# W and x sorted in SBUF before plain transposes, U turned by VectorE, batch 2 turned into PSUM

## The chip, the cores and the metric

The kernel runs on one core of a Trainium2 chip. The metric is device time in microseconds (us), the median of three runs: 279.19 us before the change. The core has five engines with queues of their own: PE (TensorE, whose weight loads are listed as PEld), DVE (VectorE), ACT (ScalarE), POOL (GpSimd) and SP (SyncE, which here only issues DMA). PE writes to PSUM alone, eight banks of 128x512 floats; POOL cannot reach PSUM. Semaphores order everything across engines, and each engine runs its own list in order.

## The reference

Two conditional layers with a residual each, on x of 16 batches of 512 rows (tokens) by 512 channels, in fp32:

```python
U = (mu @ W_dec + b_dec).reshape(B, 513, 30)        # mu is 16x256, W_dec 256x15390
param = einsum('bik,kj->bij', U, V)                 # rank 30
x = x + einsum('bsd,bde->bse', x, param[:, :-1]) + param[:, -1][:, None]
styles = w @ (affine_w * gain).T + affine_b         # w is the same 16x256
dcoefs = rsqrt(sum((weight * styles)**2) + 1e-8)
y = einsum('blc,oc->blo', x * styles, weight) * dcoefs
x = x + clip(y + bias, -256, 256)
```

The first layer is never formed as 512x512 matrices: h = U^T x is 30 by 512 per batch and V^T h is added to x ("rank update"). The second is one 512x512x512 product per batch with a weight that all batches share.

## The kernel before, in words

All arithmetic is on x turned to channels by tokens, four channel tiles `c` of 128 channels and 512 tokens. A channel tile holds channels a*128 + c*32 + j for a = 0..3 and j = 0..31, so that VectorE's transpose, which turns 32x32 blocks, can turn a block of x in place; the same order is used for W, V and U.

The main product is done in three passes (high by high, high by low, low by high part) with 128x512 matmuls, 12 per tile of 128 outputs: `main_tile`, lines 858 to 860. Four tiles make a batch. Batches 2 to 15 are the steady part (`step`, one per batch). `next_h` (line 806) makes h of a coming batch, ACT and DVE split it into high and low halves (`stack_h`), `add_rank` (line 829) adds V^T h to x in PSUM (`xt_ps`, four banks), then ACT (`split_one`) and DVE (`split_x1`) make the two halves `xm_hi`, `xm_lo` that the tiles read.

Batches 0 and 1 are "early": their tiles (`early_tile`) are computed from plain x, before U is known, to fill PE while W_dec (15.7 MB in 8 chunks of two halves, `load_dec`, three buffers `dec`) comes from memory. `make_u(q)` (line 798) multiplies a chunk as soon as both halves have landed, ACT copies the result to `u_rows` (`keep_rows`). The rank updates of batches 0 and 1 are done late, inside the steady part.

Ahead of the early tiles PE turns W, then x of batch 0, each by 64 matmuls against the identity (`turn_rows`, line 774) in which each reads a 128x32 strip, so that the channel order comes out right; x of batch 1 is turned likewise between chunks. U is turned by 30 PE transposes (`turn_u`, line 888) between the pieces of early tile (1,2), after all 8 chunks, and DVE adds the bias into `u_all` (line 609, 8 instructions). x of batch 2 is loaded in 512-byte runs (`load_x`), turned by DVE (`turn_x`, line 505) into SBUF and copied by ACT into PSUM (`copy_xt`).

Order on each engine is the order in which the code is written. DMA of W goes out on ACT's queue, affine_w, x and W_dec on SP's.

Of the kernel before, what the change touches and what calls it, by code (L numbers as in the profile page):

```python
# [7 lines left out]
ALU = mybir.AluOpType  # L8
# [6 lines left out]
def build(nc, x, cond, w_dec, b_dec, v_mat, weight, bias, affine_w, affine_b, out):  # L15
# [15 lines left out]
    KB = 4  # L31
    U_BANKS = -(-K // KB)
# [11 lines left out]
    with ctx:  # L44
# [6 lines left out]
        def sem(name):  # L51
# [33 lines left out]

        w_rows = z_blocks[0][:, :, :].rearrange("p (t n) k -> p t (n k)", t=NT)
        early_rows = [buf[:, :, :].rearrange("p (t n) k -> p t (n k)", t=NT) for buf in x_blocks]
        v_raw = z_blocks[1][:, 0:4, :].rearrange("p n k -> p (n k)")
# [8 lines left out]
                 for buf in dec]  # L97
        xt = [slots[n][:, 0:CT, :] for n in range(2)]
        late_y = [[slots[0][:, CT + t, :] for t in range(3)] + [slots[1][:, CT, :]],
                  [slots[2][:, t, :] for t in range(NT)]]  # L100
        late_x1 = slots[2][:, NT, :]
# [8 lines left out]
        turn_ps = (*y_ps, r_ps)  # L110
# [39 lines left out]
        last_row_kept = sem("last_row_kept")  # L150
        v_ordered = sem("v_ordered")
# [84 lines left out]
        def _(eng):  # L236
# [15 lines left out]
            for q in range(CHUNKS):  # L252
                load_dec(q)
                if q == 3:
                    eng.dma_start(early_rows[1], early_v[1]).then_inc(x_loaded[1], 16)

            eng.wait_ge(dec_loaded[(CHUNKS - 2) % DEC_BUFS][MT - 1], 16 * ((CHUNKS - 2) // DEC_BUFS + 1))
            load_x(EARLY)
            eng.wait_ge(xt_turned, CT * 2)
# [34 lines left out]
        def _(eng):  # L294
# [38 lines left out]
            def keep_early_y(e, t):  # L333
                if e == 0 and t == 0:
                    eng.wait_ge(d_ready, 1)
                if e == 1 and t == 0:
                    eng.wait_ge(u_made, 6)
# [45 lines left out]
            square_w(2)  # L383
            square_w(3)
# [5 lines left out]
            for c in range(1, CT):  # L390
                split_early_x(0, c)
            keep_rows(0)
# [20 lines left out]
            keep_rows(4)  # L413
            for c in range(CT):
                split_early_x(1, c)
            keep_rows(5)
            keep_early_y(1, 0)
            eng.wait_ge(va_done, 1)
            for e in range(EARLY):
# [3 lines left out]
                last.then_inc(va_hi_done, 1)  # L423
            keep_rows(6)
            keep_early_y(1, 1)
            keep_rows(7)
            copy_xt(EARLY, 0)
            keep_early_y(1, 2)
            copy_xt(EARLY, 2)
            stack_h(EARLY)  # L430

            def keep_x1(b, c0):
                n = b - EARLY
                eng.wait_ge(x1_done, CT * n + c0 + 2)
                if n >= 2:
                    eng.wait_ge(z_ready, NT * (n - 2) + c0 + 2)
# [10 lines left out]
            stack_h(EARLY + 1)  # L447

            def step(b, last=False):
                if not last:  # L450
                    for c0 in range(0, CT, 2):
                        copy_xt(b + 1, c0)
                if b > EARLY:
                    scale_y(b - 1, 3)
                scale_y(b, 0)
                if b == EARLY:
                    scale_y(b, 1)
# [28 lines left out]
        def _(eng):  # L486
# [52 lines left out]

            eng.wait_ge(small_kept, 1)  # L540
# [50 lines left out]
            last.then_inc(vt_lo_done, 1)  # L591
            keep_early_x(1, 0)
# [3 lines left out]
            split_early_x(1, CT - 1)  # L596
            for e in range(EARLY):
                eng.wait_ge(va_hi_done, e + 1)
                eng.tensor_tensor(va_stat[e][group1, :], h_ps[e * GR:(e + 1) * GR, :],
                                  va_stat[e][group1, :].bitcast(fp32), ALU.subtract).then_inc(va_ready, 1)  # L600
            for c in range(CT):
                turn_x(EARLY, c)

            eng.wait_ge(u_zeroed, 1)
            eng.wait_ge(bdec_loaded, 16 * QUADS)
            for n, k0 in enumerate(range(0, K, KB)):
                ranks = min(KB, K - k0)
                eng.wait_ge(u_turned, n + 1)
                eng.tensor_tensor(  # L609
# [404 lines left out]
```

## Time and profile before

| what | value |
|---|---|
| median of 3 runs | 279.19 us (278.45 to 279.49) |
| profiled execution | 279.45 us, of which the span from first to last instruction is 277.7 us |
| PE busy | 256.0 us (92%) |
| DVE, ACT, POOL busy | 177.0, 187.6, 119.5 us (64%, 68%, 43%) |
| chain that ended last | PE 78%, DMA 12%, DVE 3%, ACT 2% |
| first steady tile, tile 0 of batch 2, starts at | 79.88 us |

The table is read from the end back: from the first steady tile on, PE is the engine that is busy without a break up to the last tiles of batch 15. Ahead of it, in the first 80 us, PE, the transfers of W, W_dec and x, and short pieces of ACT and DVE take turns in the chain.

### The profile page before, as it was taken

What the parts mean: (1) busy time and instruction counts of PE and PEld (TensorE: products, weight loads), DVE (VectorE), ACT (ScalarE), POOL (GpSimd) and SP (SyncE); (2) the same over time, 40 slices, a digit from 0 to 9 for tenths busy, and PEclk for the clock granted to TensorE, in tenths of its full rate; (3) what the DMA queues carried; (4) which work ended last, traced back from release to release, by engine and by line L of the source; (5) the groups of instructions that cost most, each with busy time, mean ns of one, the idle gap of its engine ahead of it and who ended that gap; (6) DMA issues with size and microseconds to landing.
All of it is one profiled execution on the core that took longest, in us unless ns stands there. A gap on an engine that the chain in (4) does not pass through costs nothing.

```text
span 277.7 us, 5280 instructions
## 1 busy us (share of the span) xinstructions
PE 256.0 (92%) x1987; PEld 196.1 (71%) x1987; DVE 177.0 (64%) x325; ACT 187.6 (68%) x301; POOL 119.5 (43%) x134
## 2 busy tenths in 40 slices
PE   3589998798979999999999999999999999999990
PEld 2485663564856777778787877777878787878880
DVE  0064420436596776787888887688788888772543
ACT  3172641347458979997979795999797979797430
POOL 4100000003001654567575757456757575847650
PEclk9999999999999999999999999999999999999997
DMA  6999999997743657494858575719994805050975
GB/s 203 300 353 384 388 377 384 384 212 177 154 113 63 128 114 191 94 208 117 190 114 191 119 185 118 187 45 269 231 216 109 195 2 151 2 151 19 244 195 151
DMA packets 75118, 51.57 MB, mean 186 GB/s; under 512 B 3276, under 2 KB 73436, under 8 KB 75092
## 3 DMA queue, kind: packets, MB, share of 16 engines
q1 hardware_dynamic: 72400, 49.31, 66.3%
q10 hardware_dynamic: 2692, 1.92, 2.3%
q8 instruction: 16, 0.26, 0.4%
q14 instruction: 10, 0.08, 0.1%
HBM read 34.44 MB, written 16.78 MB: 184 GB/s over the span
## 4 chain that ended last, share of the span: by engine, by line
PE 78%; DMA 12%; DVE 3%; ACT 2%; issue 1%; SPq 1%; POOLq 0%; ACTq 0%; POOL 0%
PE y_ps L858 19%; PE y_ps L860 18%; PE y_ps L859 18%; PE h_ps L806 5%; DMA dec<-in_L_cond_W_dec_dram 5%; PE xt_ps L829 4%; DMA x_blocks<-in_x_dram 4%; PE xt_ps L774 3%; DMA z_blocks<-in_L_cond_weight_dram 3%; PE y_ps L798 3%; PE xt_ps L858 1%; PE xt_ps L860 1%; PE xt_ps L859 1%; PE r_ps L806 1%; DVE dec L505 1%
## 5 line engine op out<-in xcount | busy, mean ns | idle before, releaser
L858 PE MATMUL y_ps<-xm_hi,w_hi 128*128 128x512 f32 (+1 forms) x228 | 91.2, 400 | 1.5 <-DVE xm_lo L516 1.4
L859 PE MATMUL y_ps<-xm_lo,w_hi 128*128 128x512 f32 (+1 forms) x228 | 89.1, 391 | 0.0
L860 PE MATMUL y_ps<-xm_hi,w_lo 128*128 128x512 f32 (+1 forms) x228 | 89.1, 391 | 0.0
L730 POOL TENSOR_TENSOR y<-y,x1t 128x512 f32<-128x512 f32 x54 | 70.1, 1297 | 8.0
L724 POOL TENSOR_SCALAR y<-y 128x512 f32<-128x512 f32 x54 | 33.3, 616 | 80.3 <-ACT y L374 80.3
L516 DVE SCALAR_TENSOR_TENSOR xm_lo<-xt_ps,s_tab,xm_hi 128x512 fp32r<-128x512 f32 x56 | 40.8, 747 | 38.0 <-ACT xm_hi L441 38.0
L374 ACT ACTIVATE y<-y_ps,cols,d_tab 128x512 f32<-128x512 f32 x55 | 42.5, 780 | 28.9 <-PE y_ps L860 28.5
L858 PEld LDWEIGHTS y_ps<-xm_hi,w_hi 128*128 128x128 f32 x228 | 42.8, 188 | 14.5 <-issue 2.5
L860 PEld LDWEIGHTS y_ps<-xm_hi,w_lo 128*128 128x128 f32 x228 | 42.9, 188 | 9.5
L859 PEld LDWEIGHTS y_ps<-xm_lo,w_hi 128*128 128x128 f32 x228 | 42.9, 188 | 8.5
L537 DVE STREAM_TRANSPOSE z_blocks<-y 128x512 f32<-128x512 f32 x54 | 36.2, 686 | 7.0 <-POOL y L730 6.9
L441 ACT ACTIVATE xm_hi<-xt_ps,s_tab 128x512 fp32r<-128x512 f32 x56 | 35.4, 696 | 1.0 <-PE xt_ps L829 1.0
L505 DVE STREAM_TRANSPOSE dec<-x_blocks 128x512 f32<-128x512 f32 x56 | 34.9, 680 | 1.0 <-DMA x_blocks<-in_x_dram 0.6
L350 ACT ACTIVATE xt_ps<-dec 128x1024 f32<-128x1024 f32 x28 | 27.4, 1004 | 1.1 <-DVE dec L505 1.0
L356 ACT ACTIVATE h_stack<-h_ps,u_last 32x128 fp32r<-32x128 f32 x56 | 20.2, 360 | 9.6 <-PE h_ps L806 8.6
L437 ACT ACTIVATE x1t<-xt_ps 128x1024 f32<-128x1024 f32 x26 | 26.6, 1022 | 0.0
L720 POOL COPY dec<-y 128x512 f32<-128x512 f32 x4 | 2.3, 617 | 51.6 <-PE y_ps L798 51.6
L524 DVE SCALAR_TENSOR_TENSOR h_stack<-h_ps,u_last,h_stack 32x128 fp32r<-32x128 f32 x56 | 19.5, 349 | 3.1 <-ACT h_stack L356 1.9
L829 PE MATMUL xt_ps<-h_stack,v_stat 96*128 96x512 f32 x56 | 15.8, 401 | 0.6 <-ACT xt_ps L350 0.6
L798 PE MATMUL y_ps<-dec,cond_t 128*32 128x480 f32 x128 | 15.2, 572 | 1.2 <-DMA dec<-in_L_cond_W_dec_dram 1.2
L806 PEld LDWEIGHTS h_ps<-dec,u_all 128*32 128x32 f32 x448 | 12.2, 143 | 5.4 <-issue 4.7
L806 PE MATMUL h_ps<-dec,u_all 128*32 128x128 f32 x448 | 15.6, 280 | 0.5 <-DVE u_all L609 0.5
(122 smaller groups left out, 249.5 us busy)
## 6 DMA issues: line engine op xcount, KB each, us to landing
dec<-in_L_cond_W_dec_dram SPq DMA_DIRECT2D x16, 960.0 KB, 13.4
x_blocks<-in_x_dram SPq DMA_DIRECT2D x56, 256.0 KB, 4.5
out_dram<-z_blocks SPq DMA_DIRECT2D x52, 256.0 KB, 3.9
x_blocks<-in_x_dram SPq DMA_DIRECT2D x2, 1024.0 KB, 12.0
z_blocks<-in_L_cond_weight_dram ACTq DMA_DIRECT2D x1, 1024.0 KB, 8.6
out_dram<-u_rows SPq DMA_DIRECT2D x4, 256.0 KB, 4.2
out_dram<-xt_early SPq DMA_DIRECT2D x4, 256.0 KB, 4.2
y<-in_L_cond_affine_w_dram SPq DMA_DIRECT2D x1, 512.0 KB, 3.7
```

The source lines that it names most:

```text
L350: eng.activation(xt_ps[:, c0:c0 + 2, :], xt[b % 2][:, c0:c0 + 2, :], ACT.Identity).then_inc(xt_copied, 2)
L374: eng.activation(y[:, t, :], y_ps[t % 2][:, :], ACT.Identity, bias=cols[:, CT + t:CT + t + 1], scale=d_tab[:, t, b:b + 1]).then_inc(y_scal ...
L441: eng.activation(xm_hi[b % 2][:, c, :], xt_ps[:, c, :], ACT.Identity, scale=s_tab[:, c, b:b + 1]).then_inc(xm_hi_done, 1)
L505: eng.transpose(xt[b % 2][:, c, :].rearrange("p (n r) -> p n r", r=Q), x_blocks[b % 2][:, :, c * Q:(c + 1) * Q])\
L516: eng.scalar_tensor_tensor(xm_lo[b % 2][:, c, :], xt_ps[:, c, :], s_tab[:, c, b:b + 1], xm_hi[b % 2][:, c, :].bitcast(fp32), ALU.mult, ALU ...
L537: eng.transpose(z_blocks[b % 2][:, :, t * Q:(t + 1) * Q], y[:, t, :].rearrange("p (n r) -> p n r", r=Q))\
L724: eng.tensor_scalar(y[:, t, :], y[:, t, :], CLAMP, -CLAMP, ALU.min, ALU.max).then_inc(clipped, 1)
L730: eng.tensor_tensor(y[:, t, :], y[:, t, :], x1t[b % 2][:, t, :], ALU.add).then_inc(z_ready, 1)
L806: last = eng.matmul(at[g * GR:(g + 1) * GR, 0:P], u_all[:, c, :, b], xt_from[:, c, g * P:(g + 1) * P], start=c == 0, stop=c == CT - 1, til ...
L858: eng.matmul(bank[:, cols], w_hi[:, c, out_cols], xm_hi[b % 2][:, c, cols], start=c == 0, stop=False)
L859: eng.matmul(bank[:, cols], w_hi[:, c, out_cols], xm_lo[b % 2][:, c, cols], start=False, stop=False)
L860: last = eng.matmul(bank[:, cols], w_lo[:, c, out_cols], xm_hi[b % 2][:, c, cols], start=False, stop=c == CT - 1)
```

## The change

Nothing of what is computed changes. Seven things are moved or replaced.

1. W and x of batches 0 to 2 are first copied within SBUF into channel-tile order (`sort_rows`, 128x512 per channel tile): W's tiles 0 and 2 by DVE, 1 and 3 by POOL, all of x by POOL. PE then turns each tile by four plain 128x128 transposes, 16 in place of 64 matmuls. W needs the sort before PE can start. x of batch 0 goes to `y_ps`, `h_ps` and one bank of `xt_ps`.
2. SP waits for affine_w to land before it issues x of batch 0; the second half of chunk 0 waits for that x; a chunk q from 2 on is issued only when chunk q-2 has landed. x of batch 1 goes out behind chunk 2 instead of chunk 3.
3. A chunk now holds two pieces of one channel tile c (before: one piece of every tile), so U of a channel tile is complete after two chunks. DVE turns it (one transpose of 128x960 and one add of 128x480 per tile, four times); PE's 30 transposes go.
4. x of batch 2 is loaded in 2 KB runs, sorted by POOL, turned by PE into `xt_ps`, and copied by DVE to SBUF for h; ACT's copies into PSUM for that batch go.
5. PE's order: x of batch 1 is turned in single tiles around early tile (0,3) and the V by W product, make_u(4) comes behind them, early tiles and make_u alternate from there; x of batch 2 is turned behind make_u(7); `next_h(2)` stands inside early tile (1,3).
6. ACT's order: `square_w` of tiles 2 and 3 and `keep_rows` 4 and 5 later; the copies of x1 of batch 2 on ACT, not DVE.
7. In the step of batch 2, `next_h(3)` stands behind tile 1 instead of tile 0 and `add_rank(3)` behind tile 2 instead of tile 1; DVE makes `xm_lo` of batch 2 ahead of turning x of batch 3, not behind.

```diff
-        dec_blocks = dec_v[:, :, 0:C * K].rearrange("p m (a t h n) -> p m a h t n", a=QUADS, t=CT, n=CHUNK)
+        dec_blocks = dec_v[:, :, 0:C * K].rearrange("p m (a t h n) -> p m t h a n", a=QUADS, t=CT, n=CHUNK)
+        def sort_rows(eng, to, rows, c):
+            return eng.tensor_copy(to[:, c, :].rearrange("p (t a j) -> p t a j", t=NT, a=QUADS),
+                                   rows.rearrange("p t (a c j) -> p c t a j", a=QUADS, c=CT)[:, c, :, :, :])
...
+            def chunk_landed(q):
+                eng.wait_ge(dec_loaded[q % DEC_BUFS][MT - 1], 16 * (q // DEC_BUFS + 1))
             def load_dec(q):
+                if q >= 2:
+                    chunk_landed(q - 2)
                 if q >= DEC_BUFS:
                     eng.wait_ge(u_made, q - DEC_BUFS + 1)
                 for m in range(MT):
+                    if q == 0 and m == 1:
+                        eng.wait_ge(x_loaded[0], 16)
...
+            eng.wait_ge(affine_loaded, 16)
             eng.dma_start(early_rows[0], early_v[0]).then_inc(x_loaded[0], 16)
...
-            load_x(EARLY)
-            eng.wait_ge(xt_turned, CT * 2)
+            eng.dma_start(early_rows[0], early_v[EARLY]).then_inc(x_loaded[0], 16)
+            eng.wait_ge(x_loaded[0], 16 * 2)
             load_x(EARLY + 1)
...
+            def turn_u(c):                                   # vector engine
+                eng.wait_ge(u_in_rows, 2 * c + 2)
...
+                eng.transpose(u_blocks[c % 2], u_rows[:, 2 * c * CHUNK:2 * (c + 1) * CHUNK]
+                              .rearrange("p (j k) -> p k j", k=K)).then_inc(u_turned, 1)
+                eng.wait_ge(u_turned, c + 1)
+                eng.tensor_tensor(u_all[:, c, 0:K, :], u_blocks[c % 2][:, :, 0:B],
+                                  bdec_col[:, c, :].unsqueeze(2).broadcast_to([P, K, B]), ALU.add).then_inc(u_kept, 1)
...
+            def sort_x(b):                                   # gpsimd
+                for c in range(CT):
+                    sort_rows(eng, x_sorted[b], early_rows[b % 2], c).then_inc(x_ordered, 1)
...
-            def turn_rows(rows, c):
+            def turn_rows(rows, c, bank):
                 for t in range(NT):
-                    for a in range(QUADS):
-                        last = eng.matmul(xt_ps[quads[a], c, t * P:(t + 1) * P],
-                                          rows[:, t, a * P + c * Q:a * P + (c + 1) * Q], ident[:, :], start=t == 0,
-                                          stop=t == NT - 1, tile_position=(0, a * Q))
+                    last = eng.matmul(bank[:, t * P:(t + 1) * P], rows[:, c, t * P:(t + 1) * P], ident[:, :], is_transpose=True,
+                                      start=t == 0, stop=t == NT - 1)
                 return last
...
+            turn_second(3)
+            make_u(4)
+            early_tile(1, 0)
             make_u(5)
+            early_tile(1, 1)
             make_u(6)
+            early_tile(1, 2)
             make_u(7)
+            for c in range(CT):
+                turn_x(EARLY, c)
+            early_tile(1, 3, range(1))
             next_h(EARLY)
+            early_tile(1, 3, range(1, CT))
             add_rank(EARLY)
```

On SP, the head of its list before; names with `in_` are the inputs, `dec0` to `dec2` are the buffers of W_dec chunks, `x_blocks0` and `x_blocks1` take x of batches 0 and 1:

```order
L249 DMA y<-in_L1_cond_affine_w_dram 128x4x256
L250 DMA x_blocks0<-in_x_dram 128x4x512
L245 DMA dec0<-in_L0_cond_W_dec_dram 128x4x480 [waits weight_loaded]
L245 DMA dec0<-in_L0_cond_W_dec_dram 128x4x480
L245 DMA dec1<-in_L0_cond_W_dec_dram 128x4x480 x2
L245 DMA dec2<-in_L0_cond_W_dec_dram 128x4x480 x2
```

The same place with the change:

```order
L267 DMA y<-in_L1_cond_affine_w_dram 128x4x256
L269 DMA x_blocks0<-in_x_dram 128x4x512 [waits affine_loaded]
L263 DMA dec0<-in_L0_cond_W_dec_dram 128x4x480 [waits weight_loaded]
L263 DMA dec0<-in_L0_cond_W_dec_dram 128x4x480 [waits x_loaded0]
L263 DMA dec1<-in_L0_cond_W_dec_dram 128x4x480 x2
L263 DMA dec2<-in_L0_cond_W_dec_dram 128x4x480 [waits dec_loaded0_1]
L263 DMA dec2<-in_L0_cond_W_dec_dram 128x4x480
L274 DMA x_blocks1<-in_x_dram 128x4x512
L263 DMA dec0<-in_L0_cond_W_dec_dram 128x4x480 [waits u_made,dec_loaded1_1]
```

x of batch 0 now stands behind affine_w; the second half of chunk 0, with every transfer behind it, waits for that x; and chunk 2 (`dec2`) waits for chunk 0.

On PE, from the turn of W to the second half of chunk 0, before (`z_blocks0` holds W, `x_blocks0` x):

```order
L774 MATMUL xt_ps<-ident,z_blocks0 32x128 [waits weight_loaded]
L774 MATMUL xt_ps<-ident,z_blocks0 32x128 x63
L786 MATMUL r_ps<-y,cond_t 32x128 [waits affine_kept]
L786 MATMUL r_ps<-y,cond_t 32x128 x7
L774 MATMUL xt_ps<-ident,x_blocks0 32x128 [waits w_squared,x_loaded0]
L774 MATMUL xt_ps<-ident,x_blocks0 32x128 x15
L774 MATMUL xt_ps<-ident,x_blocks0 32x128 [waits w_squared]
```

With the change (`x1t1` holds the sorted W, `z_blocks0` the sorted x):

```order
L822 MATMUL xt_ps<-ident,x1t1 128x128 [waits w_ordered0]
L822 MATMUL xt_ps<-ident,x1t1 128x128 x3
L822 MATMUL xt_ps<-ident,x1t1 128x128 [waits w_ordered1]
L822 MATMUL xt_ps<-ident,x1t1 128x128 x3
L833 MATMUL r_ps<-y,cond_t 32x128 [waits affine_kept]
L833 MATMUL r_ps<-y,cond_t 32x128 x7
L822 MATMUL y_ps0<-ident,z_blocks0 128x128 [waits x_ordered,w_squared,small_kept]
L822 MATMUL y_ps0<-ident,z_blocks0 128x128 x3
L822 MATMUL y_ps1<-ident,z_blocks0 128x128 [waits x_ordered]
L822 MATMUL y_ps1<-ident,z_blocks0 128x128 x3
```

PE now waits for the sorting engines (`w_ordered`, `x_ordered`) and not for the transfers themselves, and each group of 16 has become a group of 4.

On DVE, from the last early halves to the first split of h, before:

```order
L599 TENSOR_TENSOR va_stat<-h_ps,va_stat 32x512 [waits va_hi_done] x2
L505 STREAM_TRANSPOSE dec<-x_blocks 128x512 [waits u_made,x_loaded0]
L505 STREAM_TRANSPOSE dec<-x_blocks 128x512 x3
L609 TENSOR_TENSOR u_all<-y_ps,bdec_col 128x4x4x16 [waits u_turned,bdec_loaded,u_zeroed]
L609 TENSOR_TENSOR u_all<-y_ps,bdec_col 128x4x4x16 [waits u_turned]
L609 TENSOR_TENSOR u_all<-r_ps,bdec_col 128x4x4x16 [waits u_turned]
...
L609 TENSOR_TENSOR u_all<-y_ps,bdec_col 128x2x4x16 [waits u_turned]
L524 SCALAR_TENSOR_TENSOR h_stack<-h_ps,u_last,h_stack 32x128 [waits h_hi_done] x4
```

With the change:

```order
L640 TENSOR_TENSOR va_stat<-h_ps,va_stat 32x512 [waits va_hi_done] x2
L625 STREAM_TRANSPOSE z_blocks<-u_rows 128x960 [waits u_kept,u_in_rows]
L628 TENSOR_TENSOR u_all<-z_blocks,bdec_col 128x480 [waits u_turned]
L625 STREAM_TRANSPOSE z_blocks<-u_rows 128x960 [waits u_kept,u_in_rows]
L628 TENSOR_TENSOR u_all<-z_blocks,bdec_col 128x480 [waits u_turned]
L517 COPY dec<-xt_ps 128x512 [waits u_made,rows_turned]
L517 COPY dec<-xt_ps 128x512 [waits rows_turned] x3
L547 SCALAR_TENSOR_TENSOR h_stack<-h_ps,u_last,h_stack 32x128 [waits h_hi_done] x4
```

U of tiles 0 and 1 has moved ahead of these rows; the last U transpose, its add and the four copies of x of batch 2 now stand in series ahead of h.

## Rows read from the trace of the kernel before

**Rows 1.** The page's part 4, the chain that ended last, by engine.

```profile
PE 78%; DMA 12%; DVE 3%; ACT 2%; issue 1%; SPq 1%; POOLq 0%; ACTq 0%; POOL 0%
```

**Rows 2.** The same chain up to 85 us: start us, length us, engine, written tile.

```profile
1.63 8.61 DMA z_blocks<-in_L_cond_weight_dram
10.28 5.91 PE xt_ps L774 x128
...
27.78 0.87 PE r_ps L904 x32
28.66 0.43 PE xt_ps L858
...
31.61 1.75 PE y_ps L798 x16
33.36 0.59 PE r_ps L913 x4
...
34.62 0.43 PE xt_ps L858
...
40.88 13.48 DMA dec<-in_L_cond_W_dec_dram
...
55.85 10.33 DMA x_blocks<-in_x_dram
...
73.43 1.12 PE h_ps L806 x32
...
77.49 0.25 PE xt_ps L829
...
79.07 0.76 DVE xm_lo L516
79.88 0.50 PE y_ps L858
```

**Rows 3.** Two stretches of W's turn: length, busy us (records) by engine, PEclk, DMA.

```profile
10.28:14.80 4.52, 4.52 (x88) 4.18 (x92) 0.87 (x2) 1.41 (x3) 0.94 (x2) 1.00 0.82 245
14.90:16.00 1.10, 1.10 (x48) 1.10 (x44) 0.41 (x1) 0.78 (x3) 0.00 (x0) 1.00 1.04 367
```

**Rows 4.** Groups by form over the span: busy us, mean ns of one, idle before.

```profile
L505 DVE STREAM_TRANSPOSE dec<-x_blocks 128x512 f32<-128x512 f32 x56 | 34.9, 680 | 1.0 <-DMA x_blocks<-in_x_dram 0.6
...
L632 DVE TENSOR_SCALAR dec<-dec 128x512 f32<-128x512 f32 x8 | 3.3, 418 | 0.0
...
L609 DVE TENSOR_TENSOR u_all<-y_ps,bdec_col 128x256 f32<-128x256 f32 x5 | 2.0, 423 | 1.0 <-PE y_ps L888 0.9
L768 PE MATMUL y_ps<-ident,y 128*128 128x128 f32 x8 | 2.0, 428 | 1.4 <-DMA y<-in_L_cond_affine_w_dram 1.4
...
L715 POOL COPY z_blocks<-z_blocks 128x512 f32<-128x512 f32 x1 | 0.6, 617 | 0.0
...
L563 DVE STREAM_TRANSPOSE z_blocks<-r_ps 128x128 f32<-128x128 f32 x1 | 0.3, 317 | 4.4 <-PE r_ps L904 4.4
```

**Rows 5.** DMA issues of x batch 0 and chunk 0's two halves, with landing.

```profile
L250 SPq DMA_DIRECT2D x_blocks<-in_x_dram x1: 509/509/509, 1.6 to 1.6; - x1
...
DMA to landing us min/median/max: 10.2/10.2/10.2
...
L245 SPq DMA_DIRECT2D dec<-in_L_cond_W_dec_dram x1: 368/368/368, 10.3 to 10.3; - x1
...
DMA to landing us min/median/max: 5.9/5.9/5.9
...
L245 SPq DMA_DIRECT2D dec<-in_L_cond_W_dec_dram x1: 509/509/509, 10.7 to 10.7; - x1
...
DMA to landing us min/median/max: 9.9/9.9/9.9
```

**Rows 6.** DVE in order of time: start us, us, x of batch 3 turned.

```profile
76.55 2.49 DVE L505 STREAM_TRANSPOSE dec<-x_blocks 128x512 f32<-128x512 f32 x4
```

**Rows 7.** ACT in order of time: the last piece of h of batch 2.

```profile
76.16 0.63 ACT L359 ACTIVATE h_stack<-h_stack 32x512 fp32r<-32x512 f32 x1
```

More of the change, by code:

```diff
@@ L97, in build @@
                  for buf in dec]
[L98 to L101, printed above, removed]
+        xt = [slots[n][:, 0:CT, :] for n in (2, 0)]
+        late_y = [[slots[1][:, t, :] for t in range(NT)],
+                  [slots[2][:, CT + t, :] for t in range(3)] + [slots[0][:, CT, :]]]
+        late_x1 = slots[1][:, NT, :]
         late_z = [u_rows[:, 0:TB * RUN].rearrange("p (n k) -> p n k", k=RUN),
@@ L150, in build @@
         last_row_kept = sem("last_row_kept")
+        w_ordered = [sem(f"w_ordered{n}") for n in range(2)]
+        x_ordered = sem("x_ordered")
         v_ordered = sem("v_ordered")
@@ L391, in _ @@
                 split_early_x(0, c)
+            square_w(2)
+            square_w(3)
             keep_rows(0)
@@ L446, in _ @@
             keep_early_y(1, 3)
-            stack_h(EARLY + 1)
+            for c0 in range(0, CT, 2):
+                keep_x1(EARLY, c0)
             def step(b, last=False):
+                if b == EARLY:
+                    scale_y(b, 0)
                 if not last:
@@ L538, in turn_z @@
                     .then_inc(z_turned, 1)
+            eng.wait_ge(weight_loaded, 16)
+            for c in (0, 2):
+                sort_rows(eng, w_sorted, w_rows, c).then_inc(w_ordered[0], 1)
             eng.wait_ge(small_kept, 1)
@@ L709, in _ @@
             eng.memset(dec_last4[:, :, :, :], 0.0).then_inc(last_ready, 1)
+            def sort_x(b):
+                for c in range(CT):
+                    sort_rows(eng, x_sorted[b], early_rows[b % 2], c).then_inc(x_ordered, 1)
+            eng.wait_ge(weight_loaded, 16)
+            for c in (1, 3):
+                sort_rows(eng, w_sorted, w_rows, c).then_inc(w_ordered[1], 1)
+            for n in range(2):
+                eng.wait_ge(w_ordered[n], 2)
+            eng.wait_ge(x_loaded[0], 16)
+            sort_x(0)
             eng.wait_ge(last_ready, 1)
@@ L851, in late_h, with main_tile @@
                 product_h(e, r_ps, xt_early[e], late_h_done)
-            def main_tile(b, t, bank, cols=slice(0, S), between=None):
-                for c in range(CT):
+            def main_tile(b, t, bank, cols=slice(0, S), some=range(CT)):
+                for c in some:
                     if t == 0:
@@ L879, in tile, with turn_x @@
                 main_tile(b, t, y_ps[t % 2]).then_inc(y_done, 1)
[L881 to L892 removed]
+            def turn_x(b, c):
+                eng.wait_ge(x_ordered, CT * b + c + 1)
+                turn_rows(x_sorted[b], c, rows_bank(b, c)).then_inc(rows_turned, 1)
+            eng.wait_ge(small_kept, 1)
+            eng.wait_ge(w_squared, 2)
             for c in range(CT):
[L894 to L895 removed]
+                turn_x(0, c)
             make_u(0)
@@ L926, in _, with turn_second @@
             make_u(3)
+            def turn_second(c):
+                eng.wait_ge(early_y_kept, c + 1)
+                turn_x(1, c)
+            turn_second(0)
+            turn_second(1)
             early_tile(0, 3)
-            make_u(4)
+            turn_second(2)
             eng.wait_ge(vt_lo_done, 1)
```

157 lines of the change are left out of this document (72 added, 85 removed).

## The prediction, made before the changed kernel was run

> **What bounds the kernel now.** I read the chain that ended last first, then PE in order of time for the first 80 us, then the DMA issues with their landings. The chain gives PE 78% and DMA 12% of the span [rows 1]. From 79.88 us on, where tile 0 of batch 2 starts, PE hardly waits, so what the change is worth is read from how far that one time moves; I call it T0.
>
> Ahead of T0 the chain has four kinds of links [rows 2]. W lands at 1.63 + 8.61 = 10.24 us. PE then turns W for 5.91 us. The middle is PE work paced by chunks of W_dec: chunk 6 lands at 40.88 + 13.48 = 54.36. Last comes the transfer of x of batch 2, which ends at 55.85 + 10.33 = 66.18, with DVE's turns of it and PE's transposes of U behind it; h of batch 2 starts only at 73.43.
>
> **The pace of the chunks.** Chunk 0 lands at 10.7 + 9.9 = 20.6 [rows 5]. From there to 54.36 come six chunks of 1920 KB and x of batch 1 (1024 KB), 12,544 KB in 33.76 us: 2.69 us per 1000 KB, so 5.17 us a chunk and 2.76 us for a batch of x.
>
> **The head, step by step.** x of batch 0 lands at 1.6 + 10.2 = 11.8 [rows 5], and W shares the engines with it until 10.24. With x held back, W lands earlier by up to the time of x's 1024 KB, 2.76 us: between 7.5 and 10.24. I take 7.9, near the low end because x can start at the earliest when affine_w has landed. x itself I leave at 11.8, since the same bytes have to pass. The second half of chunk 0 is now issued then. The first half, issued with only the tail of x ahead, took 5.9 us to land [rows 5]; the same makes chunk 0 land at 17.7, 2.9 us earlier than before. Bounds: 15.6 (11.8, the tail of the first half, and half a chunk's 2.6 us) and 20.6.
>
> The sort of W adds work: POOL's rearranging copy of 128x512 took 617 ns, DVE's 128x512 pass from SBUF to SBUF 418 ns [rows 4]. Two each, so W is sorted at about 9.2; if the two engines slow each other to double, at 10.4. PE's 16 transposes cost 8 in 2.0 us at the slow pace of the head [rows 4], 4.0 us, or 4 in 0.59 at the later pace [rows 2], 2.4 us, against 5.91 us. Sorting x of batch 0 takes POOL 4 x 0.62 = 2.5 us from 11.8, 14.3 at the end. All of this is hidden: make_u(0) cannot end before chunk 0 has landed, 17.7. What the 64-matmul turns cost PE is thus not gained one for one; the head gains what the chunk gains.
>
> **The middle.** By the pace, chunk 1 lands at 22.9, chunk 2 at 28.0, x of batch 1 (now ahead of chunk 3) at 30.8, chunk 3 at 36.0, then 41.1, 46.3, 51.5, chunk 7 at 56.6, x of batch 2 at 59.4. PE's pieces [rows 2]: a tile 31.61 - 28.66 = 2.95, make_u 1.75 (half of it, 0.88, after the second half landed), norm 0.87, V and the last row 34.62 - 33.36 = 1.26, four transposes 0.59; the V by W product has twelve 512-column matmuls like a tile, 2.95. In PE's new order:
> make_u(0) ends 17.7 + 0.88 = 18.6; tile (0,0) 21.5; make_u(1) waits for 22.9, 23.8; norm 24.6; tile 27.6; make_u(2) 29.3; V and last row 30.6; tile 33.5; make_u(3) has its first half done at 34.4, waits for 36.0, 36.9; two turns of x 38.1; tile (0,3) 41.0; turn, product, turn 45.1; make_u(4) 46.9; three times tile and make_u, 4.7 each: 61.0. The waits for chunks in this list are 0.5 and 1.6 us, 2.1 in all; from chunk 3 on PE is behind the transfers.
>
> **The tail up to T0.** POOL sorts x of batch 2 from 59.4 to 61.9 and PE's turns of it end at about 62.5, hidden behind U: ACT copies the last chunk's result in about 0.6 us (its 512-column copy takes 0.63 [rows 7]), 61.6. DVE's transpose of 128x960: 317 ns for 128 elements and 680 ns for 512 [rows 4] give 1.1 us; its add of 480 elements, by 423 ns for 256, 0.8 us: 63.5. Then four copies of x, as four DVE passes of this size took 2.49 us [rows 6]: 66.0. next_h 1.12 [rows 2]: 67.1. The halves of h were ready at 76.16 + 0.63 = 76.79 [rows 7], 2.24 us after next_h had ended at 74.55: 69.3. PE's remaining nine matmuls (three quarters of 2.95, 2.2 us) fit into that, so add_rank starts at 69.3. Before, T0 came 79.88 - 77.49 = 2.39 us behind add_rank, because DVE was turning x of batch 3 until 79.04 [rows 6] and made the first xm_lo only at 79.07 [rows 2]. The new order puts xm_lo first: 0.25 of add_rank, 0.7 for ACT's half (size as rows 7), 0.76 for xm_lo, 0.1 of hand-overs, 1.8 us. T0 = 71.1.
>
> **The step of batch 2** has the same tiles, rank update and h. Turning x of batch 4 now follows x of batch 3's h, and PE may wait for it: a quarter of 2.49 us, 0.6 at most [rows 6]. I take 0.
>
> **Sum.** T0 moves by 79.9 - 71.1 = 8.8 us. The profiled execution took 279.45 us (1.75 outside its span), so 270.7; it lies 0.26 above the median of the runs, 279.19, so 270.4.
>
> **Unknown costs.** Chunk 0's landing: if it comes 2.1 us or more sooner, PE has no wait left and T0 gains 2.1 us, 268.3; if it does not come sooner at all, 20.6, everything is 2.9 later, 273.3. U's transpose reads with a stride of 30 elements, which no row shows; at twice the time the last one adds 1.1 us. Transposes of x at the slow pace (0.25 each) add nothing, as DVE's chain ends later.
>
> **Rivals.** *A: the clock of PE.* In the first 4.52 us of W's turn 88 records ran, 51 ns each; in a later 1.10 us 48 ran, 23 ns each [rows 3]. PEclk reads 1.00 in both, but the lengths say the lower level (1.2 GHz) first and the upper (2.4 GHz) after 4.5 us of dense plain matmuls. The new head has transposes with gaps in their place. If the level rises only inside tile (0,0), half of make_u(0) costs 0.9 and the tile up to 2.95 us more, less the 2.1 us of waits that take it up: +1.8, 272.2. Between make_u(7) at 61.0 and next_h at 66.0 PE again has only transposes and three matmuls; if the level falls there, next_h adds 1.1 and the nine matmuls 2.2 more, and the first tile up to 2.95: 276 at most. For it: the slow stretch exists. Against: short waits in the trace before show no fall. The Trainium skill, page "TensorE: Matmul & The Clock Gate", section "Part 4: PE-mode transpose", says a transpose does not count as PE activity for the clock in the way a matmul does; by that rule both places run slowly, 272 to 276. No row before has a long run of transposes alone, so I hold it unproven.
>
> *B: the gates on the chunks, the slower side.* A chunk is now issued only when the one two ahead has landed. The lone half chunk took 5.9 us, of which 2.6 is data, so 3.3 us pass before data flows [rows 5]. The chunk between holds 5.17 us of data, which covers it. If it did not, six gates (chunks 2 to 7) would each open a hole. T0 is chunk 7 plus 11.4 us (0.9 of make_u, then the tail's 0.6, 1.9, 2.5, 1.1, 2.2, 1.8, with 0.4 of hand-overs), so T0 is back at 79.88 when chunk 7 lands at 68.5: 11.9 us late, 2.0 us a gate. At the full 3.3 us a gate it is 20 us late: 287.
>
> *C: no gain.* The tail stays as long as before, since DVE now has U and the copies in series where PE and DVE shared them. From make_u(7)'s end to T0 my sum gives 10.1 us; it would have to be 19.
>
> **Chances.** The forecast with its bounds, 268 to 273.5: 0.74. A: 0.14 (most of it at 272 to 276). B far enough to end slower: 0.06. C or B in part, within 0.5%: 0.03. Still faster than 268: 0.03. So faster by over 0.5% (about what a measurement of this kernel can tell from no change) 0.91, same 0.03, slower 0.06. The predicted time is 270.4, the range 267.5 to 274.0, which leaves out B, C and the far part of A; the likeliest case alone spans 268.3 to 273.3.
>
> **What would show it.** W's DMA ends near 8 us and chunk 0 lands near 17.7; PE waits for a chunk at make_u(1) and make_u(3), and not behind; chunks land 5.2 us apart; between make_u(7) and next_h PE is idle for about 3 us with DVE's U and copies as the releaser; add_rank to tile 0 of batch 2 is 1.8 us; T0 is 71, and the stretch from T0 to the end is as long as before, 197.8 us. I am wrong if chunks land over 6 us apart, if matmuls of tile (0,0) or of the last early tile take twice 0.23 us each, or if the steady part grows.

## The result, and the profile after

The changed kernel took 275.57 us (median of 13 runs) against 279.18 of the kernel before on the same chips: a ratio of 0.9858, interval 0.9824 to 0.9891. It is faster, by 1.4% or 3.6 us where 8.8 us were forecast, and outside the range of 267.5 to 274.0. One run took 417.13 us, at a mean granted clock of 0.571; it and the runs of 277.51 and 278.09 us are counted in the median and left out of the ratio. The profiled execution took 276.57 us, span 274.8.

From T0, the start of tile 0 of batch 2, to the end it took 198.1 us (197.8 before), so the change is in T0 alone: 79.88 before, 71.1 forecast, 76.71 now. The page's chain by engine, beside [rows 1]:

```profile
PE 82%; DMA 7%; DVE 4%; ACT 3%; issue 1%; POOLq 0%; POOL 0%; SPq 0%; ACTq 0%
```

The same chain up to 85 us, in order of time, answers to [rows 2]:

```profile
5.25 7.43 DMA x_blocks<-in_x_dram
12.70 7.65 DMA dec<-in_L_cond_W_dec_dram
20.40 1.83 PE y_ps L845 x8
...
22.95 0.43 PE xt_ps L909
...
38.75 1.75 PE y_ps L845 x16
...
62.06 1.79 PE y_ps L845 x16
63.87 0.58 ACT u_rows L349
64.48 2.06 DVE z_blocks L625
66.60 0.77 issue
67.36 2.50 DVE dec L517 x4
70.00 1.15 PE h_ps L853 x30
71.14 0.73 PE r_ps L908
71.87 0.43 PE r_ps L909
...
74.91 0.25 PE xt_ps L877
...
75.91 0.76 DVE xm_lo L539
76.71 0.50 PE y_ps L908
```

W's turn and x's transfer behind chunk 6 are off the chain, as the change meant; DMA fell from 12% to 7%. The new links are x of batch 0 and the second half of chunk 0, one behind the other, and in the tail the series ScalarE's copy, VectorE's U (L625, and its add, which stands as "issue"), VectorE's four copies of x, h. Two places show matmuls of 0.43 us where the same ones take 0.23 elsewhere: tile (0,0) and the nine matmuls behind h. The stretches say why (length, busy us and records of PE, PEld, DVE, ACT and POOL, granted clock, DMA share, GB/s):

```profile
10.00:15.00 5.00, 4.90 (x41) 4.11 (x40) 3.12 (x6) 3.24 (x6) 2.57 (x5) 1.00 0.88 274
15.00:20.00 5.00, 1.85 (x15) 0.64 (x13) 4.81 (x8) 2.69 (x4) 1.07 (x3) 0.97 1.02 378
20.00:25.00 5.00, 4.60 (x15) 2.47 (x16) 1.05 (x3) 1.73 (x4) 0.00 (x0) 0.50 1.05 383
25.00:30.00 5.00, 5.00 (x56) 2.98 (x55) 0.11 (x1) 0.99 (x2) 0.00 (x0) 0.84 1.03 373
...
65.00:70.00 5.00, 2.69 (x20) 1.87 (x18) 4.78 (x6) 0.00 (x0) 3.92 (x7) 1.00 1.01 210
70.00:75.00 5.00, 5.00 (x43) 3.98 (x44) 1.40 (x4) 2.07 (x5) 0.00 (x0) 0.66 0.92 199
```

The granted clock is at the lower level (0.50, 1.2 GHz) from 19.7 to 26.6 and from 70.9 to 74.4 us. Ahead of both, PE had little to do: 1.85 of 5 us busy while it waited for chunk 0, 2.69 of 5 while it waited for VectorE. In the kernel before, the level stayed up from 14.9 to 274.3 us.

VectorE in the tail, beside the forms of [rows 4] and the four passes of [rows 6]:

```profile
L517 DVE COPY dec<-xt_ps 128x512 f32<-128x512 f32 x4 | 2.5, 683 | 0.0
L625 DVE STREAM_TRANSPOSE z_blocks<-u_rows 128x960 f32<-128x960 f32 x1 | 2.1, 2052 | 4.8 <-ACT u_rows L349 4.8
L628 DVE TENSOR_TENSOR u_all<-z_blocks,bdec_col 128x480 f32<-128x480 f32 x1 | 0.8, 771 | 0.0
```

### The profile page after: what moved, and what is told of

Its sections match the earlier page's. It is cut to its first block, busy times and chain, and to the rows that moved or that the text cites. A ratio compares the mean times of both kernels' runs of the same rounds, so it can differ in the third digit from the quotient of the medians.

```text
span 274.8 us, 4599 instructions
## 1 busy us (share of the span) xinstructions
PE 252.7 (92%) x1637; PEld 190.6 (69%) x1637; DVE 184.5 (67%) x323; ACT 187.3 (68%) x301; POOL 129.0 (47%) x148
## 4 chain that ended last, share of the span: by engine, by line
PE 82%; DMA 7%; DVE 4%; ACT 3%; issue 1%; POOLq 0%; POOL 0%; SPq 0%; ACTq 0%
PE y_ps L908 19%; PE y_ps L909 17%; PE y_ps L910 17%; PE y_ps L845 5%; PE h_ps L853 5%; PE xt_ps L877 4%; PE xt_ps L908 3%; DMA dec<-in_L_cond_W_dec_dram 3%; DMA x_blocks<-in_x_dram 3%; PE xt_ps L910 3%; PE xt_ps L909 3%; DMA y<-in_L_cond_affine_w_dram 1%; ACT xm_hi L457 1%; DVE dec L517 1%; PE r_ps L853 1%
## 5 line engine op out<-in xcount | busy, mean ns | idle before, releaser
L908 PE MATMUL y_ps<-xm_hi,w_hi 128*128 128x512 f32 (+1 forms) x224 | 89.6, 400 | 0.9 <-DVE xm_lo L539 0.9
L909 PE MATMUL y_ps<-xm_lo,w_hi 128*128 128x512 f32 (+1 forms) x224 | 87.6, 391 | 0.0
L910 PE MATMUL y_ps<-xm_hi,w_lo 128*128 128x512 f32 (+1 forms) x224 | 87.4, 390 | 0.0
L539 DVE SCALAR_TENSOR_TENSOR xm_lo<-xt_ps,s_tab,xm_hi 128x512 fp32r<-128x512 f32 x56 | 40.7, 747 | 38.2 <-ACT xm_hi L457 38.2
L908 PEld LDWEIGHTS y_ps<-xm_hi,w_hi 128*128 128x128 f32 x224 | 42.1, 188 | 13.2 <-issue 2.4
L910 PEld LDWEIGHTS y_ps<-xm_hi,w_lo 128*128 128x128 f32 x224 | 42.1, 188 | 9.4
L909 PEld LDWEIGHTS y_ps<-xm_lo,w_hi 128*128 128x128 f32 x224 | 42.2, 188 | 8.3
L528 DVE STREAM_TRANSPOSE dec<-x_blocks 128x512 f32<-128x512 f32 x52 | 32.4, 679 | 0.4
L453 ACT ACTIVATE x1t<-xt_ps 128x1024 f32<-128x1024 f32 x28 | 28.4, 1020 | 0.4 <-PE xt_ps L877 0.4
L224 POOL COPY x1t<-x_blocks 128x512 f32<-128x512 f32 x8 | 5.2, 696 | 44.0 <-DMA x_blocks<-in_x_dram 44.0
L366 ACT ACTIVATE xt_ps<-dec 128x1024 f32<-128x1024 f32 x26 | 25.4, 1007 | 0.0
```

The costliest lines, as they stand in the source:

```text
L528: eng.transpose(xt[b % 2][:, c, :].rearrange("p (n r) -> p n r", r=Q), x_blocks[b % 2][:, :, c * Q:(c + 1) * Q])\
L539: eng.scalar_tensor_tensor(xm_lo[b % 2][:, c, :], xt_ps[:, c, :], s_tab[:, c, b:b + 1], xm_hi[b % 2][:, c, :].bitcast(fp32), ALU.mult, ALU ...
L908: eng.matmul(bank[:, cols], w_hi[:, c, out_cols], xm_hi[b % 2][:, c, cols], start=c == 0, stop=False)
L909: eng.matmul(bank[:, cols], w_hi[:, c, out_cols], xm_lo[b % 2][:, c, cols], start=False, stop=False)
L910: last = eng.matmul(bank[:, cols], w_lo[:, c, out_cols], xm_hi[b % 2][:, c, cols], start=False, stop=c == CT - 1)
```

## The experiments

All are edits of the changed kernel. Its ratio to the kernel before, 0.9858 (0.9824 to 0.9891), is what theirs are compared with; medians of different chips are not.

My theory after the profile: three terms made T0 late, namely chunk 0, U's transpose, and PE's clock in both places. The rivals: the clock costs nothing, as waits for chunks take it up; transposes, not idle time, let it fall; the tail is long because VectorE does everything in series, whatever each piece takes.

**The tail's wait filled.** Ahead of h of batch 2:

```
             early_tile(1, 3, range(1))
+            eng.wait_ge(u_in_rows, CHUNKS - 1)
+            for n in range(8):
+                eng.matmul(y_ps[0][:, :], w_hi[:, n % CT, 0:P], xm_hi[1][:, n % CT, :], start=True, stop=True)
             next_h(EARLY)
```

> Adds eight matmuls of 512 columns (1.84 us at the upper clock) whose result is thrown away into PE's wait of 2.3 us ahead of h of batch 2. If the sparse work ahead of it is what lowered the granted clock to 0.5 from 70.9 to 74.4 us, the clock stays at 1.0 there, the nine matmuls behind h take 2.2 us instead of 3.77, and add_rank is bounded by the halves of h: 1.5 us less, about 274.1. If the fall has another cause (a fixed time, or what happened at 62 to 66 us), the low stretch stays and the time is 275.6 or a little more.

Measured: 0.9776 (0.9743 to 0.9809), runs of 272.9 to 274.2 us. The two intervals do not touch: work that is thrown away made this kernel 0.8% faster. Its profile shows no low stretch ahead of the end, and from h to T0 it takes 5.5 us (68.71 to 74.20) in place of 6.7 (70.00 to 76.71).

Next, the same wait filled with transposes:

```
+                eng.matmul(y_ps[0][:, n % NT * P:(n % NT + 1) * P], x_sorted[EARLY][:, n % CT, 0:P], ident[:, :],
+                           is_transpose=True, start=True, stop=True)
```

> The same place as in the run with eight matmuls, but filled with twelve 128x128 transposes thrown away (1.77 us at 0.147 us each), so that PE is as busy. If any work of PE holds its clock, the result is that of the matmuls: about 274.1, no low stretch. If transposes do not hold it, the clock falls at about 71 us as before and the time stays at 275.6.

Measured: 0.9843 (0.98 to 0.9885), and no fall in the tail in its profile either (h to T0 5.5 us); one in the head, where this kernel is as the changed one. The ratio does not tell the two theories apart, so the next pair asks for the kind of work alone, by counts long past the wait (the first two lines are the loop of transposes, the last two that of matmuls):

```
-            for n in range(12):
+            for n in range(96):
...
-            for n in range(8):
+            for n in range(50):
```

> Ninety-six transposes of 128x128, back to back (11.8 us at 0.123 us each), thrown away, ahead of h of batch 2. If a transpose does not hold PE's clock as a matmul does, the granted clock falls to 0.5 while they run, whatever the moment, and the transposes double in length. If it does, the level stays at 1.0 and they take 11.8 us, the time about 9.5 us more than that of the changed kernel.

> The control: fifty matmuls of 512 columns, back to back (11.8 us at 0.235 us each), in the same place. The granted clock should stay at 1.0 throughout by either theory; if it falls here too, something else than the kind of the work lowers it at about 70 us.

Measured: 281.01 and 283.35 us, one execution each. The long row of transposes as one group, and the stretches from 66 to 78 us, through it and into the matmuls behind it:

```profile
L1003 PE MATMUL y_ps<-ident,x1t 128*128 128x128 f32 x96 | 10.6, 273 | 0.0
```

```profile
66.00:70.00 4.00, 4.00 (x39) 4.00 (x38) 2.62 (x5) 0.00 (x0) 0.61 (x1) 1.00 0.34 59
70.00:74.00 4.00, 4.00 (x39) 4.00 (x38) 0.00 (x0) 0.00 (x0) 0.00 (x0) 1.00 1.12 239
74.00:78.00 4.00, 4.00 (x54) 3.49 (x53) 0.60 (x2) 0.99 (x3) 0.00 (x0) 1.00 0.15 24
```

For 10.6 us PE did nothing but transposes (0.111 us each) and the level stayed at 1.00 through them and through the matmuls behind. Fifty matmuls held it as well. The control fell elsewhere, at 38.6 us, behind a wait of PE of 1.8 us for chunk 3:

```profile
35.00:38.50 3.50, 1.68 (x14) 0.33 (x16) 0.00 (x0) 0.78 (x1) 0.00 (x0) 1.00 1.10 353
38.50:42.00 3.50, 3.50 (x18) 2.36 (x11) 1.14 (x2) 0.57 (x1) 0.00 (x0) 0.51 1.06 376
```

So it is idle time, not the kind of work, that goes ahead of the falls here. A wait of that size does not always bring one: the kernel with ScalarE's copies, below, waited 1.9 us for the same chunk without a fall. The rule that I had weighed, of the Trainium skill, "TensorE: Matmul & The Clock Gate", section "Part 4: PE-mode transpose", by which a transpose does not count as PE activity in the way a matmul does, would have had the level fall in the row of transposes; this trace disagrees with it for 4-byte transposes of 128x128.

**The head's wait filled**, between the halves of make_u(0), with and without a filled tail:

```
                 for m in range(MT):
+                    if q == 0 and m == 1:
+                        for n in range(16):
+                            eng.matmul(r_ps[:, 2 * P:4 * P], w_hi[:, n % CT, 0:P], w_hi[:, n % CT, 0:2 * P],
+                                       start=True, stop=True)
```

> Sixteen matmuls of 256 columns (1.7 us at the upper clock), thrown away, in PE's wait for the second half of chunk 0. If the idle wait there is what lowers the clock at 19 to 20 us, the head stays at the upper level and the half make_u behind it takes 0.9 us. If the clock in the head is what costs the time, the median falls by 1.5 us or more; if the waits for chunks 1 to 3 take the saving up again (in the run with eight matmuls in the tail the head stayed at the upper level by itself and PE then waited 1.8 us for chunk 3), the runs' spread narrows at its upper end only and the median stays at 274.5 to 275.5, since the fall in the tail is left.

> The matmuls in both places. If the tail's clock is the larger part and the head's is taken up by the chunks, this is the same as with the tail's matmuls alone: 273.1, no low stretch anywhere before the end. If both cost, it is 272 or less.

> The head as in the run with matmuls in both places, but the tail's wait filled with twelve transposes. With the head steady, what is left of the spread comes from the tail. If transposes hold the clock as matmuls do, all runs lie at 273 to 274 as with matmuls in both places. If they do not, some executions fall to the lower level at about 70 us: a median 0.5 to 1.5 us above that of the matmuls and a wider spread.

Measured: head alone 0.9854 (0.9824 to 0.9884), no gain; its profile has no fall in the head and one in the tail. Head and tail with matmuls 0.9821 (0.9794 to 0.9848), with transposes in the tail 0.9825 (0.9792 to 0.9858); neither profile has a fall. With the head filled, transposes do as well as matmuls. The 273.1 of the tail alone was not reached by matmuls in both (runs of 272.9 to 275.0), which I can't explain. So a gain from filling the tail is clear in one kernel of four; in the other three the ratio lies 0.2 to 0.4% under that of the changed kernel, within the intervals.

**The landing of chunk 0.** In one kernel the wait for x of batch 0 moved from chunk 0's second half to chunk 1; in the other ScalarE issues the loads of V and of W_dec's last columns later, behind square_w(3) in place of its copies of affine_w:

```
-                    if q == 0 and m == 1:
+                    if q == 1 and m == 0:
                         eng.wait_ge(x_loaded[0], 16)
```

```
             square_w(3)
+            eng.wait_ge(v_zeroed, 1)
+            for g in range(4):
+                eng.dma_start(v_raw[g * GR:g * GR + K, :], v_mat).then_inc(v_loaded, 16)
+            eng.dma_start(dec_last[:, :, :], dec_v[:, :, C * K:(C + 1) * K]).then_inc(last_loaded, 16)
             keep_rows(0)
```

> The wait for x of batch 0 stands ahead of chunk 1 instead of ahead of the second half of chunk 0. Theory: chunk 0 came late (20.35 us) because its second half was issued at 12.7 with the 1920 KB of chunk 1 right behind it on the same engines. Then chunk 0 lands at about 16 to 17 and x of batch 0 at 14 to 15, the 3.1 us wait in make_u(0) goes, PE's clock does not fall at 19.7, and tile 0 of batch 2 starts 2.5 to 4 us earlier: 271.6 to 273.1. Rival: the bytes ahead of chunk 0 set its landing whatever the order; it lands at 19 or later, x of batch 0 is later by as much as the order shifts, and the time is 275 to 277.

> The loads of V and of the last columns of W_dec (387 packets, most of 120 bytes) are issued by ScalarE behind its squares of W at about 20 us instead of at 10.5 us, while chunk 0 is under way. From 10 to 15 us the engines moved 200 to 330 KB a us where they move 390 later. If these small packets are the cause, chunk 0 lands 1.5 to 2 us earlier (17.5 to 18.5) and so does chunk 3, and tile 0 of batch 2 starts 1 to 2 us earlier: about 274. If the transfers of chunk 0 are slow there by themselves, chunk 0 still lands at 19 to 20.4 and the time stays at 275.6.

Measured: 0.9839 (0.9789 to 0.9888) and 0.9822 (0.9794 to 0.9851), neither told apart from the changed kernel. With the wait moved, chunk 0 landed at 19.3 us and not at 16 to 17, PE still waited 3.1 us for chunks in the head, and make_u(0) ended at 21.2 us; the theory that the order of the two halves and chunk 1 sets the landing fell. With the small loads later chunk 0 landed at 18.8 and make_u(0) ended at 19.9, but chunk 3 came no sooner (make_u(3) ended at 39.4), and the engines moved 269 GB/s from 10 to 15 us. What holds the transfers at 274 GB/s there in the changed kernel stays open; in the kernel before it was 256, so the change did not bring it.

**U read in a row.** ScalarE writes U with the rank ahead of the channel:

```
-                eng.activation(u_rows[:, q * CHUNK:(q + 1) * CHUNK], y_ps[q % 2][:, 0:CHUNK], ACT.Identity)\
+                eng.activation(u_by_rank[:, q // 2, :, half],
+                               y_ps[q % 2][:, 0:CHUNK].rearrange("p (j k) -> p k j", k=K), ACT.Identity)\
...
-                eng.transpose(u_blocks[c % 2], u_rows[:, 2 * c * CHUNK:2 * (c + 1) * CHUNK]
-                              .rearrange("p (j k) -> p k j", k=K)).then_inc(u_turned, 1)
+                eng.transpose(u_blocks[c % 2], u_by_rank[:, c, :, :]).then_inc(u_turned, 1)
```

> ScalarE writes the chunks of U with the rank ahead of the channel, so VectorE's transpose of 128x960 reads runs of 32 elements in a row instead of elements 30 apart. If the stride is what made that transpose 2.05 us, it takes about 1.1 us now, U is ready 1.0 us earlier, and the time is that of the changed kernel less 1.0: about 274.6. If the size alone sets it (960 elements and many blocks), it stays at 2.05 and the time at 275.6. Either way ScalarE's copies of U (0.58 us each) could grow with the strided read of PSUM; if the last one doubles, 0.6 of the gain is lost.

Measured: 0.9789 (0.9751 to 0.9828), which is about the changed kernel's lower end. The mechanism is plain in its profile, where ScalarE's copies stayed at 0.57 us:

```profile
L628 DVE STREAM_TRANSPOSE z_blocks<-u_rows 128x960 f32<-128x960 f32 x1 | 1.2, 1179 | 7.4 <-ACT u_rows L351 7.4
L630 DVE TENSOR_TENSOR u_all<-z_blocks,bdec_col 128x480 f32<-128x480 f32 x1 | 1.1, 1098 | 0.0
```

The stride of 30 cost 0.87 us; the last add took 1.10 us in place of 0.77, which gave back 0.33. From make_u(7)'s end to h it took 5.6 us in place of 6.2.

**The copies of x moved to ScalarE**, behind its last copy of U, and taken from VectorE:

```
             keep_rows(7)
+            for c in range(CT):
+                eng.wait_ge(rows_turned, CT * EARLY + c + 1)
+                eng.activation(xt[0][:, c, :], rows_bank(EARLY, c), ACT.Identity).then_inc(xt_turned, 1)
             stack_h(EARLY)
...
-            for c in range(CT):
-                keep_early_x(EARLY, c)
             stack_h(EARLY)
```

The second kernel has this edit and that of U together.

> ScalarE, idle from 64.5 to 70 us, copies x of batch 2 out of PSUM in place of VectorE, whose four copies (2.5 us) stood in series behind U. If this series is what sets h of batch 2, h starts when U is ready (67.4 in the changed kernel) or ScalarE's last copy ends (about 67.6 to 67.9), 2.1 to 2.3 us earlier: a median of 273.3, and PE's idle time ahead of h falls from 2.3 us to under 0.5. If the copies are slowed by PE's transposes or by POOL's sort, so that they end at 69 or later, under 1 us is gained.

> ScalarE's copies of x of batch 2 and the rank ahead of the channel in U, together. If both gains are on the path, U is ready 0.7 to 0.9 us earlier again, but ScalarE's copies then end last, so the sum is bounded by them: 272.5 to 273. With h close behind the transposes PE has no idle gap of over 0.5 us, and if sparse work lowers the clock the tail should show the lower level more seldom: the largest of the runs under 275.

Measured: 0.9683 (0.9635 to 0.9732), a median of 270.38 us where 273.3 was expected, and with U in a row 0.9692 (0.9646 to 0.9738). This beats both kernels: 3.2% under the kernel before. The chain of the first in the tail:

```profile
60.01 1.79 PE y_ps L846 x16
...
61.82 0.58 ACT u_rows L349
...
62.43 2.08 DVE z_blocks L628
...
64.53 0.93 DVE u_all L631
...
65.50 1.12 PE h_ps L854 x32
...
71.00 0.51 PE y_ps L909
```

ScalarE's copies (0.60 us each) are off the chain; h starts 3.7 us behind make_u(7) in place of 6.2, which is the 2.5 us of the four copies. PE waited 1.2 us ahead of h, and the tail has no fall: 1.2 us more, which the expectation had not counted. The two make 3.7 of the 4.9 us between the two ratios; the rest is not accounted for. U in a row added nothing: in that profile x of batch 2 came later, and POOL's sort of it held PE for 1.9 us.

**What the clock costs.** Three further profiled executions of the changed kernel as it is (repeats 1 to 3), and a kernel with the edits of ScalarE's copies and of the head's sixteen matmuls:

> The changed kernel again, for its profile. If the falls of PE's clock are what makes its runs differ, tile 0 of batch 2 starts at 74 to 74.5 us where neither the head nor the tail has one, at 75.5 with one in the tail, at 73 to 74.5 with a short one in the head (taken up by the wait for chunk 3), and at 76.7 only with both, and the time is 198 us more than that. If the start differs by more than 0.7 us among executions with the same falls, something else spreads them.

> The changed kernel a second time, for its profile: the same numbers are expected of it as of the first further look, by the falls of the clock that it shows.

> The changed kernel a third time, for its profile: the same numbers are expected of it as of the first further look, by the falls of the clock that it shows.

> ScalarE's copies, with sixteen matmuls of 256 columns in the head's wait. If a fall in the head costs time (chunk 3 waits for the end of make_u(0), and x of batch 2 comes later with it), the runs' upper end falls and the median with it, by 0.3 to 1.0 us below 270.4. If the wait for chunk 3 takes up whatever the head loses, the median stays at 270.4 and the spread at 269.7 to 271.6.

Measured: 274.33, 274.03 and 275.71 us; the last 0.9689 (0.9652 to 0.9727), so filling the head again gave nothing. The profiled executions side by side ("wait" is PE's idle time just ahead of h, by the row of its matmuls):

| kernel | fall in head | make_u(3) ends | wait for h | fall in tail | h to T0 | T0 |
|---|---|---|---|---|---|---|
| changed | long | 40.5 | 2.3 | yes | 6.7 | 76.7 |
| repeat 1 | no | 38.3 | 3.4 | yes | 6.8 | 74.5 |
| repeat 2 | short | 38.2 | 3.4 | yes | 6.7 | 74.4 |
| repeat 3 | no | 38.5 | 4.0 | yes, long | 7.4 | 75.8 |
| head filled | no | 39.1 | 3.8 | yes | 6.7 | 75.6 |
| small loads later | no | 39.4 | 3.4 | yes | 6.7 | 75.7 |
| wait moved | short | 38.2 | 0.8 | no | 5.5 | 73.3 |
| U in a row | short | 38.5 | 0.2 | no | 5.5 | 73.0 |
| tail filled | no | 39.0 | 2.0 | no | 5.5 | 74.2 |
| ScalarE's copies | no | 38.4 | 1.2 | no | 5.5 | 71.0 |

All six executions in which PE stood for 2.3 to 4.0 us ahead of h with no work put in have the fall in the tail; all nine others, with a shorter wait or with work put into it, have none (four in the table; the transposes in the tail, the two kernels filled in both places, and the two other kernels with ScalarE's copies). In one of the nine PE stood as long in all, but in pieces: with the wait moved it was 2.2, 0.3 and 0.8 us, as x of batch 2 was sorted later and held up its turns. A fall in the tail costs 1.2 us, the long one 1.9.

In the head, the four kernels with the wait filled show no fall, and six of the thirteen other executions have one. The length of the waits does not tell which: with 0.95 and 1.43 us in the head the kernel with twelve transposes in the tail fell, with 0.92 and 1.45 the one with ninety-six did not. A short fall there costs nothing that shows: make_u(3) ended at 38.1 to 38.5 with one and at 38.2 to 39.4 without, as PE then found 0 to 0.3 us of the wait for chunk 3 left, and 1.0 to 1.9 us without a fall. The long one of the first profile used that wait up, PE never waited for a chunk behind it, and make_u(3) ended at 40.5. But chunk 3 itself landed later in that execution, at 38.1 against 37.2 in repeat 1, where make_u(3) ended 1.1 us behind the landing. Without the fall it would have ended at about 39.2, an estimate from these figures: the late chunk accounts for 0.9 us of the 2.2 between the two executions, the long fall for 1.3.

The row of the wait in repeat 1, and the two stretches around it:

```profile
L853 PE MATMUL h_ps<-dec,u_all 128*32 128x128 f32 x32 | 1.8, 389 | 3.4 <-DVE dec L517 3.4
```

```profile
66.00:70.00 4.00, 2.30 (x33) 1.85 (x34) 1.63 (x4) 0.44 (x2) 0.00 (x0) 0.75 0.39 108
70.00:74.00 4.00, 3.59 (x13) 2.56 (x11) 1.66 (x5) 2.69 (x6) 0.00 (x0) 0.82 0.94 165
```

The expectation that the time goes with the falls held in part: repeats 1 and 2 agree to 0.1 us in T0, but repeats 1 and 3, both with a fall in the tail alone, differ by 1.3 us where 75.5 was expected of both, and T0 of the four kernels with a filled tail and no fall in it lies between 73.1 and 74.2, by when make_u(3) ended (38.2 to 39.0): the transfers spread the times too.

## Why the prediction was wrong

The direction and the place were right; three terms of the sum were too small, one of them by the rival that I had given 0.14. T0 by its segments, in us:

| segment | forecast | changed | repeat 1 | tail filled | ScalarE's copies |
|---|---|---|---|---|---|
| to the end of make_u(3) | 36.9 | 40.5 | 38.3 | 39.0 | 38.4 |
| to the end of make_u(7) | 24.1 | 23.3 | 23.3 | 23.3 | 23.3 |
| to the start of h | 5.0 | 6.2 | 6.1 | 6.4 | 3.7 |
| to T0 | 5.1 | 6.7 | 6.8 | 5.5 | 5.5 |
| T0 | 71.1 | 76.7 | 74.5 | 74.2 | 71.0 |

- **Failed: chunk 0 at 17.7, and with it the chunks behind.** In the profiled execution it landed at 12.70 + 7.65 = 20.35, near the bound of 20.6; in the three repeats at 19.2 to 19.4, and in the profiles of the experiments at 18.5 to 19.3. The term gave the second half the 5.9 us that the first one had taken in [rows 5], and counted the first half, which still had to land, in its lower bound alone. That one landed no sooner than before: at 16.1 in both kernels (10.3 + 5.9 before, 8.7 + 7.4 now), behind the same W, affine_w and x.

```profile
L263 SPq DMA_DIRECT2D dec<-in_L_cond_W_dec_dram x1: 368/368/368, 8.7 to 8.7; - x1
...
DMA to landing us min/median/max: 7.4/7.4/7.4
```

A landing at 17.7 would have left the second half 1.6 us, where the forecast's own pace asks 2.6 for its data: 18.7, an estimate from these figures, was near the best to hope for. The prediction had said of x that the same bytes have to pass; that held for the first half too. Why the second half then took 2.8 to 4.2 us behind the first in these four executions is not shown. In repeat 1 chunk 1 landed at 24.3 (forecast 22.9) and chunk 3 at 37.2 (36.0): 1.2 to 1.4 us late. The pace itself held: 12.9 us for chunk 2, x of batch 1 and chunk 3, where the forecast has 13.1.
- **Failed: the level of PE's clock, rival A.** The sum held a wait of 3 us ahead of next_h and priced what stood behind it at the upper level; the level fell there in all four profiled executions of the changed kernel. Rival A sized the tail's part up to 276 in all (its three terms give 276.7); it is 1.2 us at the usual fall. In the profiled execution next_h stayed at 1.15 us, the nine matmuls took 3.8 in place of 2.3, and the first tile of batch 2 ran at the upper level again. Its reason was wrong: transposes hold the level (10.6 us of them at 1.00), the wait for VectorE does not. In the head the fall came otherwise than rival A had it: x's transposes already ran at 0.14 us each (8 in 1.12) where W's had taken 0.23 (16 in 3.68), and the level fell behind them, in the wait for chunk 0; repeats 1 and 3 have no fall there.
- **Failed: U's transpose at 1.1 us.** It took 2.06, near the bound of twice that. Reading runs of 32 in place of a stride of 30 gives 1.18, so the extrapolation from [rows 4] was right for a plain read only.
- Small: from h to T0 0.4 us more than forecast where the clock stays up. W landed 7.1 us after its issue at 1.6, 8.7 and not 7.9; x of batch 0 at 12.7 and not 11.8; all of it lies under chunk 0's landing. x of batch 2 landed at 60.4 to 60.6 in the repeats and at 63.9 in the profiled execution (forecast 59.4), hidden behind U.
- Right: the four copies (2.50 us, forecast 2.49), next_h (1.15, 1.12), the add of U (0.77, 0.8), add_rank to T0 (1.80, 1.8), the waits for chunks at make_u(1) and make_u(3) and not behind in repeats 1 and 3 (0.2 and 1.2 us, forecast 0.5 and 1.6; none in the two executions with a fall in the head), PE's pieces of the middle (0.8 us under the forecast), and 198.1 us from T0 on. In the step of batch 2, PE waited 0.8 us for the turn of x of batch 4, forecast 0 with 0.6 at most.
- Rival B, holes at the gates: the engines moved 387 GB/s from 24 to 37 us, so there were none in that stretch; from 46 to 48 us they moved 251, where no chunk held PE up. Rival C did not happen.

The sum: of the 5.6 us that T0 of the profiled execution is late, chunks account for 2.3 (1.4 as in repeat 1, and 0.9 by which chunk 3 landed later still), the long fall in the head for 1.3, U's path for 1.2 (1.0 of it the transpose), the tail's fall for 1.2, the rest of h to T0 for 0.4, less 0.8 in the middle. For an execution as in repeat 1, 3.4 us late, the 0.9 and the long fall drop out. That chunk 0's lateness comes from the small loads, or from the wait for x, was tried and not shown.

## What to carry to other kernels

When a wait is left ahead of dense matmuls, price it twice: the wait itself, and the matmuls behind it at the lower level. When a sum puts passes of one engine in series on the path, look which other engine is idle there first: moving four copies to ScalarE gave 1.8%, more than anything that hid or filled the wait. And the landing of a transfer is read from all bytes in flight with it, not from the time of a lone one.

## What was not expected of the hardware

- VectorE's 32x32 block transpose of 128x960 took 2.05 us reading elements 30 apart and 1.18 us reading them in runs of 32; ScalarE's copy that makes the runs took 0.57 us with or without the strided read of PSUM.
- A row of 96 transposes of 128x128, 0.111 us each, kept PE at the upper level. Eight matmuls thrown away in a wait kept the level up behind it, worth 1.2 us from h to T0 in the profile and 0.8% in the ratio; with the head filled as well it was 0.4%, within the changed kernel's interval.
